# Eight-core metaformer: late token weights of both mixtures through memory, with smaller edits in attention and in the channel stage

## The chip, the cores and the metric

One Trainium2 chip, eight cores, one image on each; every core holds all the weights. The time is device microseconds of the slowest core. TensorE (PE) does the matrix products, VectorE (DVE), ScalarE (ACT) and GpSimd (POOL) the rest, and SyncE (SP) issues transfers.

## What is computed

Each image is 128 channels by 256 pixels. The four parts, each added to its input:

```
x = x + attention(layernorm_c(x))     # 8 heads, 16 keys sampled bilinearly at learned offsets
t = t + mixture0(layernorm_t(t))      # t: 256 tokens x 128
x = x + channels(layernorm_c(x))      # softmax over d d' + e e' (d: max, e: mean over pixels)
t = t + mixture1(layernorm_t(t))

def mixture(x):                       # 8 experts, hidden size 512, all of them computed
    comb = two largest gates' weights per token, 0 for the rest     # 256 x 8
    for e in range(8):
        out += comb[:, e:e+1] * (gelu(x @ W1[e] + b1[e]) @ W2[e] + b2[e])
```

## The kernel before

One instruction list per engine, written out by hand, with semaphores between them. An engine works its own list strictly in order, so the order of the list is a schedule. Stages: `attention()`, `experts(0)`, `channels()`, `experts(1)`.

**Split products.** Products are in fp32r, with each operand split into a high part (rounded) and a low part (the remainder), and three products for each: high x high, low x high, high x low (`three`, L445). Weights arrive as 16 loads of 512 KB into a ring of six (`raw`, L318, issued by SP when both pieces of the load six back are split). A load has two pieces. High pieces of experts 0 to 4 of mixture 0 are copied by ScalarE (`weights_hi`, L580), the others come by eleven casting transfers from POOL's queue (L960). Low pieces are made by VectorE (L714, five) and POOL (L955, 27).

**Mixture (`experts(n)`).** The 32 hidden tiles go in 17 units: fifteen of two tiles, two of one. For each unit TensorE makes `hidden(u)`, ScalarE the gelu (L652), ScalarE or VectorE the high part `hh` (`UNIT_HI`, a or d; L661, L895), VectorE the low part `hl` (L897), and TensorE `output(u)` into bank pY[e % 2]. TensorE's order is hidden 0 to 3, and then for k = 0 to 16: output(k), hidden(k+4). output(k) waits for the low part of unit k. The first output of expert e also waits for `prod` of expert e-2, and weighing e waits for POOL's sum of e-2.

**Token weights.** The weights are per token, and the outputs have tokens in the free dimension, so each expert's row of `comb` must lie in all 128 partitions (`cb`). In mixture 0 TensorE makes that with transposes of a broadcast column, four for a pair of experts (`token_weights(i)`, L526), and ScalarE copies a pair from its bank (L646). `SPREAD_AT` says behind which k of TensorE's list a pair stands, and `CB_AT` behind which k of ScalarE's. The transposes use the banks pA and pB in turn. In mixture 1 only the first pair goes that way. For the others `turned_weights` turns `comb` into 8 rows (L533), ScalarE copies them (`comb_t`, L680), and SP writes them to memory and reads them back broadcast over the partitions (L321, L325). VectorE weighs expert e behind unit k = 3 + 2e (`weigh`, L911: prod = (pY + b2) * cb), and POOL adds up (L980).

**End of mixture 0 and channel stage.** VectorE adds the sum of expert 6 (L928), weighs expert 7 and adds it (L932, `x_moe`). TensorE turns acc and the last product into the banks of the next norm (L417, L420). Then: statistics (L721, L723), the root on POOL (L965), centring, the mean of each channel as a column (L429, L625), turned into a row over a transpose (L434) and scaled by ScalarE (L628), the maximum (L807) turned likewise (L436), the scores (L811), the exponential (L630), and the weights `wde` (L818). `keep_clock` has TensorE make idle products (L338).

**Attention.** Offsets go through a tanh to distances (L754 in x, L601 in y on ScalarE). L758 takes the absolute value as max(d, -d), L761 cuts it to near = min(d, 1) - 1, and L762 multiplies x and y to `smp`. L988 on POOL adds the bias to x. L773 and L774 split the gate weights.

```
 82  SPREAD_AT = ([1, 1, 4, 6], [1])
 83  CB_AT = ([3, 3, 7, 9], [3])
498          last = ... three(pY ...)          # output(u), behind wait_ge(lo_done, K + 1)
642          act.wait_ge(cb_mm, n * E // 2 + i + 1)
646          fn(flat(cb[:, 2 * i:2 * i + 2]), (bank, other)[i % 2][:], ACT.Copy).then_inc(cb_sb, 1)
```

Of the kernel before, what the change touches and what calls it, by code (L numbers as in the profile page):

```python
# [22 lines left out]
P = 128  # L23
# [23 lines left out]
COL = {}  # L47
_at = 0
for _name, _n in (("wq", P), ("ident", P), ("group", HEADS), ("w_off1", 1), ("b_off1", 1),
# [22 lines left out]
HI_PIECES = dict(dist=2, samples=2, x1t=3, xh=1, cb=2)  # L72
# [5 lines left out]
KEEP = dict(start=12, offsets=7, samples=4, kv=1, softmax=7, norm=7, input=2, outer=6, first=1, q=1)  # L78
# [3 lines left out]
SPREAD_AT = ([1, 1, 4, 6], [1])  # L82
CB_AT = ([3, 3, 7, 9], [3])
TURNED_AT = 1
ROW_PARTS = ((2, 5), (5, E))
# [3 lines left out]
           "aaaadadaddadadaaa")  # L89
# [15 lines left out]
def metaformer(nc, x, xt, params, weights_in, out):  # L105
    ctx = ExitStack()
    with ctx:
# [145 lines left out]
        rows_in = [sem(f"rows_in{i}") for i in range(len(ROW_PARTS))]  # L253
# [3 lines left out]
        acc_most, moe_done = sem("acc_most"), sem("moe_done")  # L257
# [50 lines left out]
        def _(sp):  # L308
            sp.dma_start(xt_in[:], xt).then_inc(xt_in_done, 16)
            sp.wait_ge(xt_in_done, 16)  # L310
            for e in range(2 * E):
                if e == 1:
                    sp.dma_start(x_c[:], x).then_inc(x_in, 16)
                if e >= RAW:

                    for i in (2 * (e - RAW), 2 * (e - RAW) + 1):
                        sp.wait_ge(*split_off(i))
                sp.dma_start(raw[:, e % RAW, :], weights_in[e // E, e % E]).then_inc(w_in[e % RAW], 16)  # L318
            sp.wait_ge(prod_done, E)
            sp.wait_ge(comb_t_sb, 1)  # L320
            sp.dma_start(rows, comb_t[:]).then_inc(rows_out, 16)  # L321
            sp.wait_ge(rows_out, 16)
            for (a, b), done in zip(ROW_PARTS, rows_in):
                one = rows[a:b].rearrange("(o e) x -> o (e x)", o=1)
                sp.dma_start(flat(cb[:, a:b]), one.to_broadcast([P, (b - a) * PIX])).then_inc(done, 16)  # L325
# [6 lines left out]
        def _(pe):  # L332
# [79 lines left out]
            def channels():  # L412

                pe.wait_ge(cb_sb, E // 2)
# [35 lines left out]
            def experts(n):  # L450
# [9 lines left out]
                def hidden(u):  # L460
# [8 lines left out]
                    if u == UNITS - 2:  # L469
                        pe.wait_ge(cb_sb, E // 2 + n)  # L470
                        if n == 1:
                            pe.wait_ge(comb_t_sb, 1)
# [44 lines left out]
                def token_weights(i):  # L517
# [3 lines left out]
                    if i >= 2:  # L521
                        pe.wait_ge(cb_sb, n * E // 2 + i - 1)
                    to = (bank, other)[i % 2]
# [17 lines left out]
                for k in range(UNITS):  # L541
# [6 lines left out]
                    if n == 1 and k == TURNED_AT:  # L548
# [12 lines left out]
        def _(act):  # L561
# [72 lines left out]
            def experts(n):  # L634
# [6 lines left out]
                def token_weights(i):  # L641
                    act.wait_ge(cb_mm, n * E // 2 + i + 1)
# [3 lines left out]
                    fn(flat(cb[:, 2 * i:2 * i + 2]), (bank, other)[i % 2][:], ACT.Copy).then_inc(cb_sb, 1)  # L646
# [16 lines left out]
                for k in range(UNITS):  # L663
# [33 lines left out]
        def _(dve):  # L697
# [34 lines left out]
            def attention():  # L732
# [25 lines left out]
                link(stt(dist[:, 1:], dist[:, 1:], -1.0, dist[:, 1:], ALU.mult, ALU.max))  # L758
# [302 lines left out]
```

## Time and profile before

| | |
|---|---|
| runs | 88.9, 89.24, 89.27 us; median 89.24 |
| profiled execution | 88.26 us; span of its slowest core 86.4, of the others 85.9 to 86.4 |
| granted clock | 0.993 to 1.000 on all cores |
| busy | PE 77.9 us (90%), DVE 60.6, ACT 59.7, POOL 52.1 |
| chain that ended last | PE 62%, DVE 13%, POOL 7%, issue 6%, ACT 5%, DMA 3% |
| DMA | 15.86 MB, 183 GB/s over the span |

The span runs from the first to the last instruction of a core; about 2 us lie around it. The chain goes back from the last instruction to what released each one. Times of rows are from the span's start. PE's busy time counts idle products too, and matmuls overlap, so the start of the next one is what counts. Attention lasts until 21.7, mixture 0 until 47.5, the channel stage until 57.9, and mixture 1 to the end.

### The profile page before, as it was taken

How to read it: one execution, taken by the hardware profiler on the slowest of the kernel's cores; microseconds unless marked ns; L12 is line 12 of the kernel's file. 1: busy time of each engine (PE TensorE's matmuls, PEld its weight loads, DVE VectorE, ACT ScalarE, POOL GpSimd, SP SyncE). 2: the span in 40 equal slices, each digit the busy share in tenths (PEclk: the TensorE clock that was granted, in tenths of full speed). 3: DMA queues.
4: the chain of work that ended last, by engine and by line, in shares of the span. 5: the costliest groups of instructions: out<-in, count | busy, mean ns of one | idle time of the engine just before them, and what ended most of it. 6: DMA issues, size and time to landing. Idle time of an engine off the chain costs nothing.

```text
span 86.4 us, 1683 instructions; the slowest of 8 cores (85.9 to 86.4 us)
## 1 busy us (share of the span) xinstructions
PE 77.9 (90%) x546; PEld 63.7 (74%) x546; DVE 60.6 (70%) x171; ACT 59.7 (69%) x140; POOL 52.1 (60%) x60
## 2 busy tenths in 40 slices
PE   5987958989999999999999999789999799999950
PEld 2334535453899989999999743539999699999940
DVE  1252589857887736669988836638885899989790
ACT  4215895793799999999699023635999984976800
POOL 1030020658968897999986095693039999994300
PEclk9999999999999999999999999999999999999999
DMA  0329999989999999999999960600000292000001
GB/s 6 127 55 292 230 336 309 281 334 301 245 298 290 282 336 290 353 345 339 354 305 309 349 263 19 226 17 8 0 0 4 25 249 101 0 0 0 0 0 61
DMA packets 4920, 15.86 MB, mean 183 GB/s; under 512 B 552, under 2 KB 1200, under 8 KB 4912
## 3 DMA queue, kind: packets, MB, share of 16 engines
q1 hardware_dynamic: 3040, 9.58, 35.0%
q0 software_dynamic: 1584, 5.77, 23.0%
q10 hardware_dynamic: 288, 0.41, 1.6%
q8 instruction: 4, 0.07, 0.3%
q14 instruction: 4, 0.03, 0.2%
HBM read 15.62 MB, written 0.14 MB: 182 GB/s over the span
## 4 chain that ended last, share of the span: by engine, by line
PE 62%; DVE 13%; POOL 7%; issue 6%; ACT 5%; DMA 3%; DVEq 0%; POOLq 0%; ACTq 0%
PE pY L446 8%; PE pY L448 7%; PE pY L447 7%; PE pH L446 7%; PE pH L447 7%; PE pH L448 7%; DMA xt_in<-in_xt 3%; POOL wl L955 3%; PE pH L338 3%; POOL rstd L965 2%; DVE hl L897 2%; PE pB L526 2%; DVE xn L730 1%; POOL wh L960 1%; PE pH L478 1%
## 5 line engine op out<-in xcount | busy, mean ns | idle before, releaser
L955 POOL TENSOR_TENSOR wl<-raw,wh 128x512 fp32r<-128x512 f32 x27 | 34.2, 1289 | 12.0 <-DVE comb L885 4.8
L652 ACT ACTIVATE pH<-pH,par 128x256 f32<-128x256 f32 x60 | 24.0, 450 | 4.8 <-PE pH L448 3.2
L897 DVE TENSOR_TENSOR hl<-pH,hh 128x512 fp32r<-128x512 f32 x30 | 20.4, 690 | 6.8 <-ACT hh L661 5.0
L446 PE MATMUL pY<-hh,wh 128*128 128x256 f32 x64 | 18.7, 292 | 0.7 <-DVE hl L897 0.7
L338 PE MATMUL pH<-idle 128*128 128x512 bf16 x64 | 18.1, 419 | 0.9 <-DVE idle L934 0.9
L448 PE MATMUL pY<-hl,wh 128*128 128x256 f32 x64 | 18.0, 281 | 0.0
L447 PE MATMUL pY<-hh,wl 128*128 128x256 f32 x64 | 17.9, 279 | 0.0
L446 PE MATMUL pH<-xh,wh 128*128 128x256 f32 x56 | 16.0, 285 | 0.0
L447 PE MATMUL pH<-xh,wl 128*128 128x256 f32 x56 | 15.8, 282 | 0.0
L448 PE MATMUL pH<-xl,wh 128*128 128x256 f32 x56 | 15.8, 282 | 0.0
L661 ACT ACTIVATE hh<-pH 128x512 fp32r<-128x512 f32 x20 | 12.0, 598 | 1.7
L446 PEld LDWEIGHTS pY<-hh,wh 128*128 128x128 f32 x64 | 12.1, 189 | 1.2 <-issue 1.1
L338 PEld LDWEIGHTS pH<-idle 128*128 128x128 bf16 x64 | 7.0, 111 | 7.6 <-issue 2.7
L447 PEld LDWEIGHTS pY<-hh,wl 128*128 128x128 f32 x64 | 12.1, 189 | 0.0
L448 PEld LDWEIGHTS pY<-hl,wh 128*128 128x128 f32 x64 | 12.0, 188 | 0.0
L448 PEld LDWEIGHTS pH<-xl,wh 128*128 128x128 f32 x56 | 10.6, 190 | 0.0
L447 PEld LDWEIGHTS pH<-xh,wl 128*128 128x128 f32 x56 | 10.6, 190 | 0.0
L446 PEld LDWEIGHTS pH<-xh,wh 128*128 128x128 f32 x56 | 10.6, 189 | 0.0
L980 POOL TENSOR_TENSOR acc<-acc,prod 128x256 f32<-128x256 f32 x10 | 7.5, 746 | 2.6 <-DVE prod L911 2.4
L911 DVE SCALAR_TENSOR_TENSOR prod<-pY,par,cb 128x256 f32<-128x256 f32 x16 | 7.6, 478 | 0.8 <-PE pY L448 0.4
L965 POOL TENSOR_TENSOR rstd<-mv,half 128x2 f32<-128x2 f32 x4 | 2.9, 713 | 8.6 <-DVE mv L723 8.6
L895 DVE CAST hh<-pH 128x512 fp32r<-128x512 f32 x10 | 6.9, 686 | 0.7 <-ACT pH L652 0.6
(209 smaller groups left out, 110.6 us busy)
## 6 DMA issues: line engine op xcount, KB each, us to landing
raw<-in_weights SPq DMA_DIRECT2D x16, 512.0 KB, 8.7
wh<-in_weights POOLq DMA_DIRECT2D x11, 512.0 KB, 15.4
cb<-comb_rows SPq DMA_DIRECT2D x2, 384.0 KB, 4.9
par<-in_params ACTq DMA_DIRECT2D x1, 249.5 KB, 6.4
par<-in_params ACTq DMA_DIRECT2D x1, 152.0 KB, 3.1
xt_in<-in_xt SPq DMA_DIRECT2D x1, 128.0 KB, 2.9
x_c<-in_x SPq DMA_DIRECT2D x1, 128.0 KB, 6.6
out<-x_moe SPq DMA_DIRECT2D x1, 128.0 KB, 1.7
```

The source lines that it names most:

```text
L338: mm(pH[1][:], idle[:].to_broadcast([P, P]), idle[:].to_broadcast([P, 4 * P]), start=True, stop=True)
L446: mm(bank, hi, mh, start=first, stop=False)
L447: mm(bank, lo, mh, start=False, stop=False)
L448: return mm(bank, hi, ml, start=False, stop=last)
L652: last = fn(one, one, ACT.Gelu, bias=col(f"b1_{n}")[:, t:t + 1])
L661: fn(ring(hh, K), unit_bank(u), ACT.Copy).then_inc(hi_act, 1)
L895: nc.vector.tensor_copy(ring(hh, K), unit).then_inc(hi_dve, 1)
L897: tt(ring(hl, K), unit, ring(hh, K).bitcast(F32), ALU.subtract).then_inc(lo_done, 1)
L911: stt(prod[:, e % 2], pY[e % 2][:, 0:PIX], col(f"b2_{n}")[:, e:e + 1], cb[:, e], ALU.add, ALU.mult)\
L955: tt(w_rows(wl, i), raw_rows(i), w_rows(wh, i).bitcast(F32), ALU.subtract).then_inc(w_lo["pool"], 1)
L965: tt(rstd[:], mv[:, :, 1], half[:], ALU.pow).then_inc(root_done, 1)
L980: tt(acc[:], (resid[n] if e == 0 else acc)[:], prod[:, e % 2], ALU.add).then_inc(acc_done, 1)
```

## The change

1. Mixture 0 gets its weights of experts 4 to 7 through memory as well. TensorE makes two pairs (behind k=1 and k=4) and the turned rows (behind k=1, ahead of the first pair) instead of four pairs; ScalarE copies comb_t behind k=3 and the pairs behind k=3 and k=5. SP writes and reads the rows back right behind load 9. Two weight pieces of ScalarE move from k=3 to k=2 and k=3.
2. Absolute value of the x distances by clearing the sign bit; the x part is cut ahead of the wait for y; POOL's bias addition waits for `smp`; the gate split moves behind the copy of attT.
3. The last product of mixture 0 is weighed per token tile; its sum `x_moe` moves to POOL behind the root; TensorE turns `x_moe` behind the maximum's row. The mean row is a product of `xn` with a broadcast 1/256. Idle products there: 4 instead of 6.
4. In mixture 1 the high part of unit 3 moves from ScalarE to VectorE.

```diff
-HI_PIECES = dict(dist=2, samples=2, x1t=3, xh=1, cb=2)
+HI_PIECES = dict(dist=2, samples=2, x1t=3, xh=1, gelu=(0, 0, 1, 1))
-SPREAD_AT = ([1, 1, 4, 6], [1])
-CB_AT = ([3, 3, 7, 9], [3])
+SPREAD_AT = ([1, 4], [1])
+CB_AT = ([3, 5], [3])
+CB_COPIES = len(CB_AT[0])
-ROW_PARTS = ((2, 5), (5, E))
+ROW_PARTS = (((4, E),), ((2, 5), (5, E)))
+ROWS_AFTER_LOAD = 9
-           "aaaadadaddadadaaa")
+           "aaaddadaddadadaaa")
...
+            def rows_through_memory(n):
+                sp.wait_ge(comb_t_sb, n + 1)
+                sp.dma_start(rows, comb_t[:]).then_inc(rows_out, 16)
+                sp.wait_ge(rows_out, 16 * (n + 1))
+                for (a, b), done in zip(ROW_PARTS[n], rows_in[n]):
+                    one = rows[a:b].rearrange("(o e) x -> o (e x)", o=1)
+                    sp.dma_start(flat(cb[:, a:b]), one.to_broadcast([P, (b - a) * PIX])).then_inc(done, 16)
...
                 sp.dma_start(raw[:, e % RAW, :], weights_in[e // E, e % E]).then_inc(w_in[e % RAW], 16)
+                if e == ROWS_AFTER_LOAD:
+                    rows_through_memory(0)
             sp.wait_ge(prod_done, E)
...
+            rows_through_memory(1)
...
-                pe.wait_ge(prod_done, E)
                 for t in range(TT):
+                    pe.wait_ge(*((last0_done, 1), (prod_done, E))[t])
                     mm(x2t[t], tile(prod[:, (E - 1) % 2], t), ident, start=False, stop=True).then_inc(x2t_mm, 1)
-                pe.wait_ge(moe_done, 1)
-                for t in range(TT):
-                    mm(x3t[t], tile(x_moe[0], t), ident, start=True, stop=False)
...
-                pe.wait_ge(mean_done, 1)
-                transpose(pH[2][:, 0:P], de[:, 1:2].to_broadcast([P, P]), ident).then_inc(mean_row_mm, 1)
+                for t in range(TT):
+                    last = mm(pH[2][:, 0:P], per_pixel[:].to_broadcast([P, P]), xn[:, t], start=t == 0, stop=t == TT - 1)
+                last.then_inc(mean_row_mm, 1)
                 pe.wait_ge(max_done, 1)
                 transpose(pA[:, 0:P], de[:, 0:1].to_broadcast([P, P]), ident).then_inc(max_mm, 1)
+                pe.wait_ge(moe_done, 1)
+                for t in range(TT):
+                    mm(x3t[t], tile(x_moe[0], t), ident, start=True, stop=False)
...
-                    if i >= 2:
-                        pe.wait_ge(cb_sb, n * E // 2 + i - 1)
+                    if i == 1:
+                        pe.wait_ge(comb_t_sb, 1)
...
-                    if n == 1 and k == TURNED_AT:
+                    if k == TURNED_AT:
                         turned_weights()
...
-                    act.wait_ge(cb_mm, n * E // 2 + i + 1)
+                    act.wait_ge(cb_mm, n * CB_COPIES + i + 1)
...
-                    if n == 0 and k == CB_AT[n][0]:
-                        weights_hi(HI_PIECES["cb"])
-                    if n == 1 and k == CB_AT[n][0]:
-                        act.wait_ge(comb_t_mm, 1)
+                    if n == 0 and k < len(HI_PIECES["gelu"]):
+                        weights_hi(HI_PIECES["gelu"][k])
+                    if k == CB_AT[n][0]:
+                        act.wait_ge(comb_t_mm, n + 1)
+                        if n == 1:
+                            act.wait_ge(rows_out, 16)
                         fn(comb_t[:], other[0:E, 0:PIX], ACT.Copy).then_inc(comb_t_sb, 1)
...
-                link(stt(dist[:, 1:], dist[:, 1:], -1.0, dist[:, 1:], ALU.mult, ALU.max))
+                link(ts(dist[:, 1:].bitcast(U32), dist[:, 1:].bitcast(U32), 0x7FFFFFFF, None, ALU.bitwise_and))
+                ts(near[:, 1:], dist[:, 1:], 1.0, 1.0, ALU.min, ALU.subtract)
                 dve.wait_ge(dist_done, 1)
-                link(ts(near[:], dist[:], 1.0, 1.0, ALU.min, ALU.subtract))
+                link(ts(near[:, 0], dist[:, 0], 1.0, 1.0, ALU.min, ALU.subtract))
...
-                    if n == 0 or e < 2:
-                        dve.wait_ge(cb_sb, n * E // 2 + e // 2 + 1)
+                    if e < ROW_PARTS[n][0][0]:
+                        dve.wait_ge(cb_sb, n * CB_COPIES + e // 2 + 1)
...
-                weigh(E - 1)
-                dve.wait_ge(acc_most, n + 1)
-                dve.wait_ge(prod_done, (n + 1) * E)
-                tt(x_moe[n][:], acc[:], prod[:, (E - 1) % 2], ALU.add).then_inc(moe_done, 1)
+                if n == 0:
+                    dve.wait_ge(y_mm, LAST_OF[E - 1] + 1)
+                    for t in range(TT):
+                        stt(tile(prod[:, 1], t), tile(pY[1], t), col("b2_0")[:, E - 1:E], tile(cb[:, E - 1], t),
+                            ALU.add, ALU.mult).then_inc((last0_done, prod_done)[t], 1)
...
+            pool.wait_ge(smp_done, 1)
             tt(xb[:], x_c[:], col("b_out").to_broadcast([P, PIX]), ALU.add).then_inc(xb_done, 1)
...
             root(2)
+            pool.wait_ge(acc_most, 1)
+            pool.wait_ge(prod_done, E)
+            tt(x_moe[0][:], acc[:], prod[:, (E - 1) % 2], ALU.add).then_inc(moe_done, 1)
```

## Rows read from the trace of the kernel before

**Rows 1.** Timeline of PE in mixture 0: start, us, instruction, idle time before it.

```profile
32.14 0.36 PE L446 MATMUL pY<-hh,wh 128*128 128x256 f32 x1 [0.17 <-DVE hl L897]
...
33.64 0.60 PE L526 MATMUL pA<-par,comb 128*128 128x128 f32 x4
...
35.50 0.28 PE L446 MATMUL pY<-hh,wh 128*128 128x256 f32 x1
...
36.93 0.60 PE L526 MATMUL pB<-par,comb 128*128 128x128 f32 x4
```

**Rows 2.** Timeline of DVE in mixture 0: low parts of units 4 and 6, expert 4.

```profile
31.31 0.69 DVE L897 TENSOR_TENSOR hl<-pH,hh 128x512 fp32r<-128x512 f32 x1 [1.39 <-PE pY L448]
...
34.09 0.69 DVE L897 TENSOR_TENSOR hl<-pH,hh 128x512 fp32r<-128x512 f32 x1 [0.31 <-ACT hh L661]
...
41.71 0.47 DVE L911 SCALAR_TENSOR_TENSOR prod<-pY,par,cb 128x256 f32<-128x256 f32 x1
```

**Rows 3.** Windows of 2 us: busy us of each engine, granted clock, DMA share, GB/s.

```profile
40.00:42.00 2.00, 2.00 (x19) 2.00 (x18) 1.97 (x4) 1.46 (x4) 2.00 (x3) 1.00 1.05 346
```

**Rows 4.** Timeline in attention, of DVE and POOL: the distances and the bias addition.

```profile
9.85 0.72 DVE L758 SCALAR_TENSOR_TENSOR dist<-dist 128x256 f32<-128x256 f32 x1
10.60 0.36 DVE L761 TENSOR_SCALAR dist<-dist 128x384 f32<-128x384 f32 x1
10.99 0.42 DVE L762 TENSOR_TENSOR smp<-dist 128x256 f32<-128x256 f32 x1
...
9.61 0.67 POOL L988 TENSOR_TENSOR xb<-x_c,par 128x256 f32<-128x256 f32 x1 [4.14 <-DMA x_c<-in_x]
```

**Rows 5.** Timeline of ACT in mixture 0, from unit 3's activation to unit 6.

```profile
27.52 1.16 ACT L580 ACTIVATE wh<-raw 128x512 fp32r<-128x512 f32 x2
...
29.22 0.59 ACT L646 ACTIVATE cb<-pB 128x512 f32<-128x512 f32 x1
29.70 0.82 ACT L652 ACTIVATE pH<-pH,par 128x256 f32<-128x256 f32 x2
...
32.00 0.60 ACT L661 ACTIVATE hh<-pH 128x512 fp32r<-128x512 f32 x1
32.49 0.81 ACT L652 ACTIVATE pH<-pH,par 128x256 f32<-128x256 f32 x2
33.39 0.60 ACT L661 ACTIVATE hh<-pH 128x512 fp32r<-128x512 f32 x1
```

**Rows 6.** SP's transfers: loads 9 and 11, then the rows (landing from issue).

```profile
L318 SPq DMA_DIRECT2D raw<-in_weights x1: 328/328/328, 28.6 to 28.6; - x1
...
DMA to landing us min/median/max: 8.8/8.8/8.8
...
L318 SPq DMA_DIRECT2D raw<-in_weights x1: 327/327/327, 37.2 to 37.2; - x1
...
DMA to landing us min/median/max: 8.1/8.1/8.1
...
65.24 0.35 SPq L321 DMA_DIRECT2D comb_rows<-comb_t  x1
66.66 0.82 SPq L325 DMA_DIRECT2D cb<-comb_rows  x2
...
DMA to landing us min/median/max: 4.9/5.2/5.5
```

**Rows 7.** Timeline of PE in the channel stage.

```profile
47.63 0.46 PE L417 MATMUL pA<-par,acc 128*128 128x128 f32 x2
...
48.15 0.41 PE L420 MATMUL pA<-par,prod 128*128 128x128 f32 x2
...
52.22 0.32 PE L436 MATMUL pA<-par,de 128*128 128x128 f32 x1 [0.21 <-DVE de L807]
```

**Rows 8.** Chain of waits in mixture 1: start, us, what.

```profile
64.75 0.45 PE pB L526 x4
65.23 0.60 ACT cb L646
```

More of the change, by code:

```diff
@@ L76 @@
 POOL_LO_WINDOW = ((3, 2, 2, 2, 2, 0), (3, 2, 2, 2, 0, 0))
-KEEP = dict(start=12, offsets=7, samples=4, kv=1, softmax=7, norm=7, input=2, outer=6, first=1, q=1)
+KEEP = dict(start=12, offsets=7, samples=4, kv=1, softmax=7, norm=7, input=2, outer=4, first=1, q=1)
 LEAD = 4
 TAIL_AT = 11
-SPREAD_AT = ([1, 1, 4, 6], [1])
-CB_AT = ([3, 3, 7, 9], [3])
+SPREAD_AT = ([1, 4], [1])
+CB_AT = ([3, 5], [3])
+CB_COPIES = len(CB_AT[0])
 TURNED_AT = 1
-ROW_PARTS = ((2, 5), (5, E))
+ROW_PARTS = (((4, E),), ((2, 5), (5, E)))
+ROWS_AFTER_LOAD = 9
 WEIGH_AFTER = 3
 UNIT_HI = ("aaadaaaaaddadaaaa",
-           "aaaadadaddadadaaa")
+           "aaaddadaddadadaaa")
 UNIT_HI_ON = [{"a": "act", "d": "dve"}[letter] for letter in "".join(UNIT_HI)]
@@ L252, in metaformer @@
         comb_t_mm, comb_t_sb, rows_out = sem("comb_t_mm"), sem("comb_t_sb"), sem("rows_out")
-        rows_in = [sem(f"rows_in{i}") for i in range(len(ROW_PARTS))]
+        rows_in = [[sem(f"rows_in{n}_{i}") for i in range(len(ROW_PARTS[n]))] for n in range(2)]
         h_mm, gelu_done, hi_act, hi_dve, lo_done = (sem("h_mm"), sem("gelu_done"), sem("hi_act"), sem("hi_dve"),
@@ L318, in _ @@
                 sp.dma_start(raw[:, e % RAW, :], weights_in[e // E, e % E]).then_inc(w_in[e % RAW], 16)
+                if e == ROWS_AFTER_LOAD:
+                    rows_through_memory(0)
             sp.wait_ge(prod_done, E)
[L320 to L325, printed above, removed]
+            rows_through_memory(1)
             sp.wait_ge(moe_done, 2)
@@ L412, in channels @@
             def channels():
[L414 removed]
+                pe.wait_ge(cb_sb, CB_COPIES)
                 pe.wait_ge(acc_most, 1)
@@ L520, in token_weights @@
                     pe.wait_ge(comb_done, n + 1)
-                    if i >= 2:
-                        pe.wait_ge(cb_sb, n * E // 2 + i - 1)
-                    to = (bank, other)[i % 2]
+                    if i == 1:
+                        pe.wait_ge(comb_t_sb, 1)
+                    to = (bank, other)[i]
                     for e in range(2 * i, 2 * i + 2):
@@ L641, in token_weights @@
                 def token_weights(i):
-                    act.wait_ge(cb_mm, n * E // 2 + i + 1)
+                    act.wait_ge(cb_mm, n * CB_COPIES + i + 1)
                     if n == 1:
                         act.wait_ge(prod_done, 2 * i + 2)
-                    fn(flat(cb[:, 2 * i:2 * i + 2]), (bank, other)[i % 2][:], ACT.Copy).then_inc(cb_sb, 1)
+                    fn(flat(cb[:, 2 * i:2 * i + 2]), (bank, other)[i][:], ACT.Copy).then_inc(cb_sb, 1)
                 def activate(u):
@@ L797, in attention @@
                 nc.vector.tensor_copy(tile(attT, 1), pH[0][:, 0:P]).then_inc(attT1_sb, 1)
+                dve.wait_ge(par_in, 16)
+                gates = par[:, COL["gate0"][0]:COL["gate1"][1]].rearrange("p (l e) -> p l e", l=2)
+                link(nc.vector.tensor_copy(gate_parts[:, :, 0], gates))
+                tt(gate_parts[:, :, 1], gates, gate_parts[:, :, 0].bitcast(F32), ALU.subtract).then_inc(dve_const, 1)
                 statistics(1, x1t)
@@ L901, in weigh @@
                     dve.wait_ge(y_mm, n * UNITS + LAST_OF[e] + 1)
-                    if n == 0 or e < 2:
-                        dve.wait_ge(cb_sb, n * E // 2 + e // 2 + 1)
+                    if e < ROW_PARTS[n][0][0]:
+                        dve.wait_ge(cb_sb, n * CB_COPIES + e // 2 + 1)
                     else:
-                        for (a, b), done in zip(ROW_PARTS, rows_in):
+                        for (a, b), done in zip(ROW_PARTS[n], rows_in[n]):
                             if a <= e < b:
@@ L928, in experts @@
                 tt(acc[:], acc[:], prod[:, (E - 2) % 2], ALU.add).then_inc(acc_most, 1)
-                weigh(E - 1)
-                dve.wait_ge(acc_most, n + 1)
-                dve.wait_ge(prod_done, (n + 1) * E)
-                tt(x_moe[n][:], acc[:], prod[:, (E - 1) % 2], ALU.add).then_inc(moe_done, 1)
+                if n == 0:
[3 more added lines that the diff above has]
+                            ALU.add, ALU.mult).then_inc((last0_done, prod_done)[t], 1)
+                else:
+                    weigh(E - 1)
+                    dve.wait_ge(acc_most, n + 1)
+                    dve.wait_ge(prod_done, (n + 1) * E)
+                    tt(x_moe[1][:], acc[:], prod[:, (E - 1) % 2], ALU.add).then_inc(moe_done, 1)
             nc.vector.memset(idle[:], 0.0).then_inc(idle_ready, 1)
```

14 lines of the change are left out of this document (5 added, 9 removed).

## The prediction

> **What bounds the kernel now.** I read the cores first (all eight alike, at the full granted clock), then the chain of waits, then the timeline of each engine between 20 and 48 us, then the DMA issues with their landing. The chain runs through TensorE for most of the span. In each mixture TensorE alternates the product of unit k and the hidden layer of unit k+4 without a gap, as in the stretch of [rows 1], where 33.64 follows 32.14 by exactly the work of one product and one hidden unit. So in a mixture an edit counts if it takes products away, or if another engine hands over late. Two things decide handing over. ScalarE works its queue in order and is about 0.7 us ahead: the low part of unit 6 starts at 34.09, is done some 0.7 later [rows 2], and its product starts at 35.50 [rows 1]. And the DMA engines are full: a share of 1.05 between 40 and 42 us [rows 3]. In attention and in the channel stage one small operation waits for another, so there each step counts by itself.
>
> My sum is made against the profiled execution (88.26 us, span 86.4), and its difference is put on the median of the runs, 89.24.
>
> **Attention: -0.3.** The absolute value of the distances is one 0.72 instruction (L758), then 0.36 for 384 elements (L761), then the product at 10.99 [rows 4]. L758 becomes a one-input instruction over 256 elements. By L761's rate it takes at most 0.36, and I take 0.30. The cut to 1.0 is split into 256 and 128 elements, and the second starts before the first has ended; both together I put at 0.50 where L761 took 0.36. With gaps of 0.03, 1.14 us (9.85 to 10.99) become about 0.85. At least, the bit operation runs at L762's 0.42 and the split costs as much, which leaves nothing; at most -0.45. The trace has no bitwise operation, hence both ends. A rule agrees on the size: the Trainium skill (Vector Engine (DVE) Microarchitecture Reference, "Points that are easy to get wrong") says a scalar_tensor_tensor with two SBUF sources that aren't bf16 runs at half rate. L758's 0.72 beside L762's 0.42 fits it. The bias addition on POOL (0.67, [rows 4]) moves behind the samples and meets the next remainder of VectorE; its readers are products behind the attention scores, and its cover is that whole stage. The gate split goes behind the copy of attT, where VectorE waits for TensorE: nothing. All later weight loads of attention start 0.3 earlier too.
>
> **Mixture 0, up to product 4: -0.15 (part of the next term).** Product 4 began at 32.14, behind hl4 (31.31) and, before that, ScalarE. Between units 3 and 4 ScalarE had two weight pieces (1.16) and two copies, one each 0.48 [rows 5]. Now one copy (0.48) is replaced by comb_t's, which has half its elements: between 0.24 and 0.48, and I take 0.35. The pieces are only spread over k=2 and k=3.
>
> **Mixture 0, unit 5: +1.53, the -0.15 in it.** This is the step that I think decides. The second pair's products stand in TensorE's order behind hidden unit 8 (k=4): it was the third pair before, at 33.64, 0.60 long [rows 1]. Its copy stood at k=7 of ScalarE; now the second pair's copy stands at k=5, right behind hh5. ScalarE was through with hh5 at 32.49, when the next activation began [rows 5]. The copy must wait for products that end at 34.24, now 34.09. Behind it in ScalarE's queue stands everything of unit 6. From the end of the products: 0.03 to the copy, 0.48 to the next activation (29.22 to 29.70), 0.90 from there to hh6 (32.49 to 33.39) [rows 5], 0.70 to hl6 (34.09), 0.83 from a low part to its product (31.31 to 32.14) [rows 1, 2]. That is 2.94: product 6 at 37.03 instead of 35.50, all in the clock of before; attention's 0.3 comes off at the end. TensorE has only product 5 and hidden unit 9 to do in between (done at 35.3), so it stands still for about 1.7 us.
>
> **Rest of mixture 0: -0.28.** The fourth pair's products at 36.93 [rows 1] are gone: 0.43 with the switch to them. Their copy on ScalarE goes too, but that engine only catches up with what it lost. VectorE comes through the same hole late, and it is full there (1.97 of 2.00 us between 40 and 42, [rows 3]), so I give back 0.15: it can't catch up at units 9 and 10, whose high parts are its own. So mixture 0 ends 1.53 - 0.43 + 0.15 = 1.25 later. Bounds: +1.1 (VectorE not the limit) to +1.5 (the removed products no gain, as an engine behind them is the limit there).
>
> **Rows through memory in mixture 0: +0.6.** Weighing expert 4 was at 41.71 [rows 2]; with VectorE 1.5 later and attention 0.3 earlier it is due at 42.9. The row write is issued just behind load 9 on the same queue, since comb_t is ready at about 28.8 (the first copy started 0.48 ahead of the second's 29.22; comb_t takes that place and some 0.37, less attention's 0.3). Load 9 was issued at 28.6 and landed 8.8 later, at 37.4 [rows 6]; so now 37.1. With an empty queue, write and receipt took 65.24 to 66.66, 1.42, and the read back 4.9 to 5.5 for 384 KB. Behind load 9 the write adds between 0 and 1.42; I take 0.7, since its own start is overlapped. For the read back of 512 KB: loads 10 and 11 together, two of this size, took from 37.4 to 45.3 (issued 37.2, landed 8.1 later), 4 us each beside the cast queue; with a start of 1.7 I take 5.7. It lands at 43.5, 0.6 late. In low: 37.1 + 0 + 4.9 = 42.0, nothing late. In high: 37.1 + 1.4 + 8.8 = 47.3, 4.4 late. While VectorE waits there, unit 12's parts stand behind it, then TensorE: the wait counts in full, as TensorE's lead of 0.7 is used up by the step before. The Trainium skill (DMA: Bandwidth & Descriptors, "Queues, rings and completion order") says that descriptors of one queue are consumed in ring order on each DMA engine. Load 11 agrees: issued just before load 9 landed, with load 10 ahead of it, it took 8.1 for a size whose own part is 4 [rows 6]. By that rule the write lands behind 37; without it the write would be out by about 30.5 and this term zero, which is the first rival below. Load 10 now leaves behind the rows, and the later ones behind it; the first reader of load 10 is POOL in the channel stage, which is the cover for that.
>
> **Channels: 0.** Splitting the last product by token tile could save 0.1 to 0.2 on VectorE, but TensorE is not waiting for it last: it turns acc from 47.63, four passes of 0.11 to 0.2, and the product's tile follows at 48.15 with no gap [rows 7]. The sum x_moe leaves VectorE, whose statistics wait for TensorE anyway. On POOL it stands behind the root, so the root isn't late; two pieces shift by 0.73 into slack ahead of wde. The mean row by a product drops a hop over ScalarE, but the scores wait last for the maximum (L436 at 52.22, [rows 7]). Bounds -0.2 to +0.2.
>
> **Mixture 1: 0.** Unit 3's high part moves to VectorE, which frees 0.5 of ScalarE. But the chain there runs TensorE's token products (64.75, 0.45) into the copy at 65.23 [rows 8]: ScalarE would only wait sooner. Bounds -0.4 to +0.2.
>
> **Sum:** -0.3 + 1.25 + 0.6 + 0 + 0 = +1.55: 89.8 in the profiled execution's terms, 90.8 for the median.
>
> **Rivals.**
> - *Only ScalarE's wait* (rows land in time, because the write isn't held behind load 9 or is read back quickly): -0.3 + 1.25: 90.2. For it: the idle-queue times of [rows 6]. Against: the shares of [rows 3]. 0.22.
> - *Rows very late:* the read back takes as long as loads did, 8.8 us, and weighing expert 4 waits for 47.3: -0.3 + 1.25 + 4.4, 94.6; half of that wait gives 92.4. Its place is VectorE at k=11. It decides once the landing is past 45. 0.15.
> - *Faster (the other side):* ScalarE reaches the second copy no earlier than its products. The place is k=5. It would need ScalarE to be at hh5 1.6 us later against TensorE than [rows 1, 5] have it; then the pair costs nothing, the removed products give 0.43, product 4 gives 0.15, attention 0.3, and the rows must land by 41.4. 89.24 - 0.9 = 88.3. Against it: hh4 must be done before product 4, and one product, one hidden unit and 0.60 of token products stand between, while ScalarE has just one unit. 0.12.
> - *It cancels:* part of the wait is given back where now "issue" gaps of VectorE are, so that the result is within 0.5% (about what a measurement of this kernel tells from no change): 0.06.
>
> The forecast itself has 0.45, with a range of its own from 90.3 to 92. The range 89.2 to 93.0 leaves out the faster case, half of the cancelling one and the upper end of the late rows, 0.12 + 0.03 + 0.05. Faster 0.12, same 0.06, slower 0.82.
>
> **What would show it.** In the new profile: an idle time of ScalarE of about 1.6 us before the second cb copy, released by L526, and of TensorE before product 6, released by the low part; an idle time of VectorE before the weighing of expert 4, released by the DMA, with the read back issued after 37; L758 at 0.3; the L436 to scores path unchanged. The forecast is wrong if ScalarE's copy finds its products ready, or if mixture 0 doesn't last a good microsecond longer than before.

## The result

| | after | before | |
|---|---|---|---|
| median of the runs | 95.25 us (93.99 to 95.5) | 89.07 us (88.83 to 89.27) | ratio 1.0659 [1.0581, 1.0737] |
| profiled execution, span of the slowest core | 95.17, 93.3 | 88.26, 86.4 | +6.9 |
| granted clock of a core | 0.959 to 0.982 | 0.993 to 1.000 | |

The 95.5 counts as a run in the chip's slow state, and the ratio leaves it out.

It was 90.8 in the forecast, with 93.0 as the upper end: slower, as forecast, but by four times as much (6.2 us against 1.55). The difference of the spans is cut into stages at the first high part of x (xh, 20.97 after, 21.26 before), the end of mixture 0's last product, the second xh (64.98 after, 57.55 before) and the end:

| stage | forecast | measured |
|---|---|---|
| attention, to the first xh | -0.3 | -0.29 |
| mixture 0, to the end of its last product | +1.85 | +7.60 |
| channels, to the second xh | 0 | +0.12 |
| mixture 1, to the end | 0 | -0.53 |

### The profile after

The timeline of ScalarE, TensorE and VectorE on the slowest core (start, us, instruction, idle time before it), for what [rows 1, 2, 5] show of before:

```profile
33.73 0.60 ACT L651 ACTIVATE cb<-pB 128x512 f32<-128x512 f32 x1 [1.69 <-PE pB L531]
```

```profile
33.09 0.60 PE L531 MATMUL pB<-par,comb 128*128 128x128 f32 x4
36.66 0.36 PE L452 MATMUL pY<-hh,wh 128*128 128x256 f32 x1 [1.54 <-DVE hl L906]
...
45.39 0.28 PE L454 MATMUL pB<-xl,wh 128*128 128x256 f32 x1
49.34 0.55 PE L452 MATMUL pY<-hh,wh 128*128 128x256 f32 x1 [3.68 <-DVE hl L906]
49.70 0.41 PE L453 MATMUL pY<-hh,wl 128*128 128x256 f32 x1
...
54.39 0.41 PE L454 MATMUL pY<-hl,wh 128*128 128x256 f32 x1
54.60 0.63 PE L424 MATMUL pA<-par,acc 128*128 128x128 f32 x2
```

```profile
35.82 0.69 DVE L906 TENSOR_TENSOR hl<-pH,hh 128x512 fp32r<-128x512 f32 x1 [2.60 <-ACT hh L666]
...
41.74 1.29 DVE L906 TENSOR_TENSOR hl<-pH,hh 128x512 fp32r<-128x512 f32 x2
47.39 0.48 DVE L920 SCALAR_TENSOR_TENSOR prod<-pY,par,cb 128x256 f32<-128x256 f32 x1 [4.36 <-issue]
```

The wait at k=5 is all there: ScalarE stood 1.69 us for the second pair, and product 6 began at 36.66 where [rows 1] have 35.50, behind the low part that started at 35.82. Then VectorE stood 4.36 us ahead of weighing expert 4 ("issue": no engine released it), the low parts stood behind that, and TensorE stopped at about 45.5 for 3.8 us.

SP's queue, with the landing of the read back from its issue, for [rows 6]:

```profile
28.30 0.33 SPq L328 DMA_DIRECT2D raw<-in_weights  x1
28.68 0.63 SPq L313 DMA_DIRECT2D comb_rows<-comb_t  x1
37.41 0.34 SPq L317 DMA_DIRECT2D cb<-comb_rows  x1
...
DMA to landing us min/median/max: 9.9/9.9/9.9
```

The write was issued right behind load 9, which landed 8.8 us after its issue, at 37.1, and the write's receipt came at 37.4 (forecast 37.8). The read back then took 9.9 us and not 5.7: 37.4 + 9.9 is 47.3, and at 47.39 VectorE goes on. What the DMA queues moved in the two stretches behind the issue, 38 to 40 us and 40 to 44 us (queue, packets, MB, time of its packets as a share of 16 DMA engines' time; packets overlap, so a share can pass 100%):

```profile
q0 software_dynamic: 189, 0.69, 114.4%
...
q0 software_dynamic: 199, 0.71, 58.7%
q1 hardware_dynamic: 74, 0.30, 41.9%
```

q1 is SP's queue, q0 the one of POOL's casting transfers. Nothing of q1 moved from 38 to 40, and only 0.30 MB in the next 4 us. Its first packets came after 41.4, 4.0 us behind the issue.

The windows of 4 us show the last part (busy us of PE, PEld, DVE, ACT and POOL, then the granted clock, the DMA share and GB/s):

```profile
40.00:44.00 4.00, 4.00 (x34) 3.84 (x34) 2.97 (x5) 3.23 (x8) 4.00 (x5) 1.00 1.01 254
44.00:48.00 4.00, 1.67 (x15) 1.46 (x13) 0.61 (x2) 2.54 (x7) 0.85 (x2) 1.00 1.01 292
48.00:52.00 4.00, 2.66 (x12) 2.69 (x13) 3.50 (x7) 0.98 (x2) 2.41 (x3) 0.58 0.88 304
52.00:56.00 4.00, 4.00 (x23) 3.99 (x22) 1.61 (x5) 0.89 (x2) 0.23 (x1) 0.56 0.48 162
```

After the stop the granted clock is 0.58 and 0.56, near the lower of the two levels (1.2 of 2.4 GHz). The products from 49.70 to 54.39 are 0.213 us apart, where 0.119 stood before the stop: 22 intervals by 0.094 are 2.1 us, with the first and the last product about 2.3.

So the 7.60 of mixture 0 are: to the end of hidden unit 16 (45.5 against 44.5 of before) 1.0, with attention's 0.3 put back 1.3; the stop 3.8; the lowered clock 2.3; and 0.2 that no row names.

### The profile page after: what moved, and what is told of

Its sections match the earlier page's. It is cut to its first block, busy times and chain, and to the rows that moved or that the text cites. A ratio compares the mean times of both kernels' runs of the same rounds, so it can differ in the third digit from the quotient of the medians.

```text
span 93.3 us, 1675 instructions; the slowest of 8 cores (91.6 to 93.3 us)
## 1 busy us (share of the span) xinstructions
PE 79.5 (85%) x541; PEld 65.8 (71%) x541; DVE 60.8 (65%) x173; ACT 58.6 (63%) x138; POOL 53.2 (57%) x61
## 4 chain that ended last, share of the span: by engine, by line
PE 53%; issue 14%; DVE 11%; POOL 10%; ACT 5%; DMA 3%; DVEq 0%; POOLq 0%; ACTq 0%
PE pY L452 8%; PE pH L452 7%; PE pH L453 6%; PE pY L454 6%; PE pH L454 6%; PE pY L453 6%; POOL wl L970 4%; POOL rstd L980 3%; DMA xt_in<-in_xt 3%; PE pH L345 2%; DVE xn L737 2%; POOL acc L995 2%; ACT pH L657 2%; DVE hl L906 2%; ACT cb L651 1%
## 5 line engine op out<-in xcount | busy, mean ns | idle before, releaser
L452 PE MATMUL pY<-hh,wh 128*128 128x256 f32 x64 | 20.0, 312 | 5.8 <-DVE hl L906 5.7
L454 PE MATMUL pY<-hl,wh 128*128 128x256 f32 x64 | 19.0, 297 | 0.0
L453 PE MATMUL pY<-hh,wl 128*128 128x256 f32 x64 | 19.0, 296 | 0.0
L345 PE MATMUL pH<-idle 128*128 128x512 bf16 x62 | 17.2, 411 | 0.9 <-DVE idle L949 0.9
L452 PEld LDWEIGHTS pY<-hh,wh 128*128 128x128 f32 x64 | 13.2, 206 | 6.8 <-issue 4.9
L453 PEld LDWEIGHTS pY<-hh,wl 128*128 128x128 f32 x64 | 13.2, 207 | 0.0
L454 PEld LDWEIGHTS pY<-hl,wh 128*128 128x128 f32 x64 | 13.1, 205 | 0.0
L666 ACT ACTIVATE hh<-pH 128x512 fp32r<-128x512 f32 x19 | 11.4, 599 | 1.6
L904 DVE CAST hh<-pH 128x512 fp32r<-128x512 f32 x11 | 7.5, 686 | 0.8 <-ACT pH L657 0.7
## 6 DMA issues: line engine op xcount, KB each, us to landing
cb<-comb_rows SPq DMA_DIRECT2D x1, 512.0 KB, 10.2
```

Of the source, the lines that this page charges most:

```text
L345: mm(pH[1][:], idle[:].to_broadcast([P, P]), idle[:].to_broadcast([P, 4 * P]), start=True, stop=True)
L452: mm(bank, hi, mh, start=first, stop=False)
L453: mm(bank, lo, mh, start=False, stop=False)
L454: return mm(bank, hi, ml, start=False, stop=last)
L666: fn(ring(hh, K), unit_bank(u), ACT.Copy).then_inc(hi_act, 1)
L904: nc.vector.tensor_copy(ring(hh, K), unit).then_inc(hi_dve, 1)
```

## The experiments

Twelve kernels, each timed with the kernel before on the same chip; a ratio is always to that. In us, 0.01 of a ratio is 0.89.

The granted clock limits what a ratio can tell. The kernel before had 0.97 on average in the timings beside eleven of the twelve, and 1.00 beside the last; it took 89.4 us on chip 2 with the one and 88.3 on chip 2 with the other. Eight of the eleven had 0.95 to 0.97 as well. The run with idle products, the one with the rows behind load 8 and the one with another source for the read back had 0.99 to 1.00. By those two times (an estimate) such a difference can be worth 1.1 us or 0.012 of a ratio, so for these three the traces carry the argument and the ratios only go along with them.

### The other edits alone

```diff
 # the changed kernel with mixture 0's token weights, SP's order and ScalarE's pieces as before
-CB_AT = ([3, 5], [3])
+CB_AT = ([3, 3, 7, 9], [3])
...
-ROWS_AFTER_LOAD = 9
+ROWS_AFTER_LOAD = None
...
```

> The changed kernel without its part 1: mixture 0 has its four pairs, copies and weight pieces where they were before; the edits in attention, in the channel stage and at unit 3 of mixture 1 stay. Theory (the loss is all in part 1, the rest gains 0.3 us in attention and 0 to 0.5 in mixture 1): 88.3 to 88.8 us beside about 89.1 before. Rival (the channel edits or POOL's moved additions cost too): 89.1 or more, with the root or wde later than before.

Measured 0.9926 [0.9904, 0.9949], 0.66 us faster. All the loss, and some 0.7 more, lies in part 1 of the change.

### ScalarE's second copy alone, and unit 3's letter alone

```diff
 # the kernel before
-CB_AT = ([3, 3, 7, 9], [3])
+CB_AT = ([3, 3, 5, 9], [3])
```

> The kernel before with one number changed: the third copy stands behind k=5 of ScalarE instead of k=7, nothing through memory. It prices the step that the prediction called decisive, without the rows. Theory: ScalarE waits about 1.6 us for the products of the pair, TensorE stands about 1.7 us before product 6, and the total is +1.2 to +1.5, about 90.4 us. Rival (the slack of the later units takes it up): within 0.3 of before.

Measured 1.0151 [1.0107, 1.0195], +1.35 us; the forecast step had +1.53 with 0.15 in it for product 4. The timeline shows the same pair of waits as in the changed kernel, 1.69 and 1.54 there:

```profile
34.34 0.60 ACT L646 ACTIVATE cb<-pA 128x512 f32<-128x512 f32 x1 [1.68 <-PE pA L526]
```

```profile
37.27 0.36 PE L446 MATMUL pY<-hh,wh 128*128 128x256 f32 x1 [1.54 <-DVE hl L897]
```

```diff
 # the kernel before, UNIT_HI of mixture 1
-           "aaaadadaddadadaaa")
+           "aaaddadaddadadaaa")
```

> The kernel before with one letter changed: the high part of unit 3 of mixture 1 on VectorE. Before, VectorE started unit 4's high part 0.45 us after its gelu had ended with nothing in the trace that held it, and TensorE stood 0.5 for it. Theory A (the gap hangs on the order of the instructions there, and the letter removes it): 0.3 to 0.5 us faster, 88.8. Theory B (the letter is neutral, as the prediction had it, and the gap went for another reason, as the shorter list ahead of it): within 0.1 of before.

Measured 0.9956 [0.9938, 0.9974], -0.39 us: the -0.53 of mixture 1 are mostly this one letter. In its trace mixture 1 is 0.59 shorter than in the kernel before (28.26 us from the second xh to the end, against 28.85). Its timeline of VectorE has the high part of unit 4 behind a wait of 0.21, in the kernel before 0.58:

```profile
67.86 0.69 DVE L895 CAST hh<-pH 128x512 fp32r<-128x512 f32 x1 [0.21 <-ACT pH L652]
```

### ScalarE's copy at k=7 in the changed kernel

```diff
-CB_AT = ([3, 5], [3])
+CB_AT = ([3, 7], [3])
```

> The changed kernel with the second pair's copy behind k=7 instead of k=5, so ScalarE doesn't wait. Theory (in the changed kernel ScalarE's wait lies under the later wait for the rows, since VectorE stands until the read back lands, 47.4, whatever came before): under 0.4 us gained, 94.8 to 95.3, though the same number costs 1.4 us where nothing goes through memory. It can even be longer still, as TensorE then stands for longer and the clock falls earlier. Rival (both waits count in full): 93.9.

Measured 1.0679 [1.0645, 1.0713], no different from the changed kernel. ScalarE's copy (34.46) finds its products ready, and VectorE then stands longer for the rows, 6.01 instead of 4.36:

```profile
46.99 0.48 DVE L920 SCALAR_TENSOR_TENSOR prod<-pY,par,cb 128x256 f32<-128x256 f32 x1 [6.01 <-issue]
```

A wait of 1.5 us that is worth 1.35 alone is worth nothing while a later one ends in the same place.

### The clock

```diff
 # TensorE's list of mixture 0, ahead of output(12)
+                    if n == 0 and k == 12:
+                        keep_clock(16, 3)
...
```

> The changed kernel with 16 idle products of TensorE (3.5 us) ahead of product 12 of mixture 0, into the free bank pH3, inside the time in which it stood still. Nothing else is changed. Theory (standing still costs the clock as well: 24 products that started 0.21 us apart instead of 0.12): granted clock 1.0 throughout, mixture 0 ends 2.0 to 2.4 us earlier, about 93.0 us. Rival (the products were slow for another reason, as the DMA traffic): no change, 95.2, and 0.21 us between starts as before.

Measured 1.0472 [1.0435, 1.0508], 1.7 us faster than the changed kernel by the ratios, though the read back took 11.3 us on its slowest core, VectorE waited longer (5.16) and ScalarE's wait stayed (1.69). The windows of that kernel:

```profile
44.00:48.00 4.00, 4.00 (x26) 2.52 (x25) 0.00 (x0) 2.42 (x6) 0.65 (x1) 1.00 0.98 294
48.00:52.00 4.00, 3.03 (x20) 2.20 (x19) 3.93 (x8) 1.02 (x2) 1.81 (x3) 1.00 0.92 321
52.00:56.00 4.00, 3.88 (x26) 2.59 (x24) 2.97 (x10) 0.85 (x2) 1.62 (x3) 1.00 0.45 165
```

Its product 12 and the first turn of acc:

```profile
49.99 0.36 PE L452 MATMUL pY<-hh,wh 128*128 128x256 f32 x1 [0.97 <-DVE hl L908]
...
53.33 0.46 PE L424 MATMUL pA<-par,acc 128*128 128x128 f32 x2
```

TensorE's own work stopped for longer than in the changed kernel, but the idle products stood in the hole and the clock stayed at 1.00. From product 12 to the turn of acc it took 3.34 us where the changed kernel took 5.26 (49.34 to 54.60): the lowered clock is a cost of its own, of 1.9 us in this stretch.

### Why the read back took 10 us

Four runs ask this. First, the rows written one load earlier:

```diff
-ROWS_AFTER_LOAD = 9
+ROWS_AFTER_LOAD = 8
```

> The changed kernel with the rows' transfers ahead of load 9 instead of behind it (ROWS_AFTER_LOAD 8). Theory A (ring order: the write is held by the load ahead of it, 8.7 us): the read back is issued at about 32 instead of 37.4, lands 10 us later at about 42.5, VectorE's wait is under 0.5, the clock stays, and only ScalarE's wait is left: about 90.3 us. Theory B (the read back gets through only when the cast queue has run dry, at 42 to 44, whenever it was issued): landing at 45 to 47, 93 to 95 us.

Measured 1.0133 [1.0092, 1.0175]. The read back was issued 3.4 earlier, at 34.03, took 10.8, and VectorE's wait shrank to 1.81 and TensorE's second stop to 1.13, after which its clock stayed at 1.00 from 44 to 52. So 3.4 us earlier gave 4.7 us: 2.55 of the stop (3.68 less 1.13), and the clock's 2.3 with it.

```profile
44.96 0.49 DVE L920 SCALAR_TENSOR_TENSOR prod<-pY,par,cb 128x256 f32<-128x256 f32 x1 [1.81 <-issue]
```

Second, five of the nine casting transfers that POOL issues at 20 to 25 us moved to behind its sum of expert 4:

```diff
-POOL_CASTS = dict(softmax=2, norm1=9)
+POOL_CASTS = dict(softmax=2, norm1=4, late=5)
...
                     tt(acc[:], (resid[n] if e == 0 else acc)[:], prod[:, e % 2], ALU.add).then_inc(acc_done, 1)
+                    if n == 0 and e == 4:
+                        weights_hi(POOL_CASTS["late"])
```

> The changed kernel, but five of the eleven casting transfers (experts 3 to 7 of mixture 1) are issued behind POOL's sum of expert 4 of mixture 0 instead of at 20 to 25 us, so the cast queue is empty from about 37 on. Theory A (the read back is starved by the backlog of the cast queue): it is issued at 37.4 as before and lands 4 to 6 us later, at 42 to 43.5; VectorE's wait is under 1, the clock stays: about 90.3 us. Theory B (a source of one row for 128 partitions is slow to read by itself while eight cores run): landing stays at 46 or later, 93.5 to 95.

Measured 1.0322 [1.0293, 1.035], between the two. The trace of its slowest core parts them. SP's queue, and both queues from 36 to 42 us:

```profile
36.80 0.34 SPq L317 DMA_DIRECT2D cb<-comb_rows  x1
...
DMA to landing us min/median/max: 5.2/5.2/5.2
```

```profile
q1 hardware_dynamic: 215, 0.79, 52.4%
q0 software_dynamic: 5, 0.01, 0.4%
```

With q0 empty the same 512 KB took 5.2 us (4.0 to 7.0 over the eight cores, where the changed kernel has 9.5 to 10.2), and its first packets came 2.0 us behind the issue, not 4.0. VectorE weighed expert 4 with no wait:

```profile
43.04 0.47 DVE L920 SCALAR_TENSOR_TENSOR prod<-pY,par,cb 128x256 f32<-128x256 f32 x1
```

That is the forecast's number, under a condition that the forecast didn't set. What this kernel lost instead stands on POOL and VectorE:

```profile
44.86 0.74 POOL L995 TENSOR_TENSOR acc<-acc,prod 128x256 f32<-128x256 f32 x1
45.55 2.70 POOL L975 DMA_DIRECT2D wh<-in_weights  x5
48.22 0.79 POOL L995 TENSOR_TENSOR acc<-acc,prod 128x256 f32<-128x256 f32 x1
48.91 1.31 POOL L970 TENSOR_TENSOR wl<-raw,wh 128x512 fp32r<-128x512 f32 x1
```

```profile
49.11 1.40 DVE L937 TENSOR_TENSOR acc<-acc,prod 128x256 f32<-128x256 f32 x1 [1.00 <-POOL acc L995]
```

Five issues of 0.54 each stand ahead of POOL's last sum. Third, the same five behind that sum (`e == 5`):

> The changed kernel with five casts issued behind POOL's last sum of mixture 0 (in the run with late casts they stood ahead of that sum). Theory A (of the 2.9 us that the run with late casts lost, ScalarE's wait is 1.4 net of the other edits' gain or so, and the five casts ahead of POOL's last sum are the rest): 90.0 to 90.4, and VectorE's last sum waits for POOL under 0.3. Theory B (the read back costs more than its wait in that run too): 91 or more.

Measured 0.9993 [0.9955, 1.0032]: the five issues' place was worth 2.9 us, and with ScalarE's wait still in (1.36 ahead of product 6) the kernel is level with before. The expectation was 0.9 too high: it left out part of what is gained elsewhere. By the separate terms, +1.35 (copy alone), -0.66 (other edits alone) and -0.43 (fourth pair, priced in the forecast) make +0.26, ratio 1.003, at the upper end of the interval.

Fourth, the source of the read back. A broadcast reads one row of 4 KB 128 times; here it reads 128 different rows of the weights, so the outputs' token weights of experts 4 to 7 in mixture 0 are other numbers:

```diff
-                    sp.dma_start(flat(cb[:, a:b]), one.to_broadcast([P, (b - a) * PIX])).then_inc(done, 16)
+                    if n == 0:
+                        sp.dma_start(flat(cb[:, a:b]), weights_in[1, 7][:, 0:(b - a) * PIX]).then_inc(done, 16)
+                    else:
+                        sp.dma_start(flat(cb[:, a:b]), one.to_broadcast([P, (b - a) * PIX])).then_inc(done, 16)
```

> The changed kernel, but in mixture 0 the read back of 512 KB takes 128 different rows of the weights as its source instead of one row of token weights for all partitions; same size, queue, place and wait. It leaves out the token weights of experts 4 to 7 of mixture 0. Theory A (backlog of the cast queue): landing as before, 9 to 10.5 us after issue, at about 47. Theory B (the repeated source is what is slow): 3 us or more sooner, 92 us or less.

Measured 1.0415 [1.0371, 1.046], from two executions. The landing went from 9.9 to 8.2 (medians over the cores; 7.4 to 9.0 now, 9.5 to 10.2 in the changed kernel), and VectorE's wait on the slowest core to 3.08. Both queues there from 40 to 44 us:

```profile
q0 software_dynamic: 218, 0.79, 63.0%
q1 hardware_dynamic: 146, 0.57, 38.3%
```

In the changed kernel q1 moved 0.30 MB in 41.9% of the engines' time, here 0.57 MB in 38.3%: in these windows a byte of the repeated row took 2.1 times the packet time. The start is not what changed: on that core q1's first packets still came 3.4 us behind the issue. TensorE's second stop goes from 3.2 to 4.1 us on the eight cores down to 0.7 to 2.5, 1.9 less on average. So both hold in part: beside the cast queue the repeated source costs 1 to 2 us, while with that queue empty the repeated source lands in 5.2. The cast queue is the larger part, 9.9 against 5.2.

### The attention edits alone

```diff
 # the kernel before; POOL's bias addition and the gate split stay where they are
-                link(stt(dist[:, 1:], dist[:, 1:], -1.0, dist[:, 1:], ALU.mult, ALU.max))
+                link(ts(dist[:, 1:].bitcast(U32), dist[:, 1:].bitcast(U32), 0x7FFFFFFF, None, ALU.bitwise_and))
+                ts(near[:, 1:], dist[:, 1:], 1.0, 1.0, ALU.min, ALU.subtract)
...
```

> The kernel before with the attention edits alone (sign bit cleared, near of the two distances ahead of the wait, near of the first behind it); the gate parts stay where they were. Theory A (the stage is worth the 0.3 us that the trace of after shows in it): 0.3 below the kernel before, ratio 0.996 to 0.998. Theory B (it is given back at the load of the first weights): no difference, ratio 0.999 to 1.001.

Measured 0.9977 [0.9939, 1.0014]: inconclusive, the interval holds both. Its trace says more. POOL and VectorE on the slowest core:

```profile
10.42 0.62 POOL L989 TENSOR_TENSOR xb<-x_c,par 128x256 f32<-128x256 f32 x1 [4.93 <-DMA x_c<-in_x]
```

```profile
9.82 0.29 DVE L758 TENSOR_SCALAR dist<-dist 128x256 uint32<-128x256 uint32 x1
...
10.61 0.72 DVE L763 TENSOR_TENSOR smp<-dist 128x256 f32<-128x256 f32 x1
```

The product, 0.43 in the changed kernel, took 0.72 here and ended 0.29 after POOL's bias addition, 11.33 against 11.04. In [rows 4] it is L758 that has 0.72, and it ends at 10.57, 0.29 after POOL's 9.61 + 0.67. The other seven cores of the kernel before, where that addition fell elsewhere, decide it; core 3:

```profile
9.68 0.43 DVE L758 SCALAR_TENSOR_TENSOR dist<-dist 128x256 f32<-128x256 f32 x1
```

L758 took 0.42 or 0.43 on all seven. Its 0.72 was a collision, not a price. On two of them, cores 0 and 5, the addition met the product instead, which took 0.71 and 0.80. And core 7 of this run shows that one input is no protection, since the bit operation, 0.29 on the others, took 0.61:

```profile
9.69 0.61 DVE L758 TENSOR_SCALAR dist<-dist 128x256 uint32<-128x256 uint32 x1
```

```profile
9.54 0.61 POOL L989 TENSOR_TENSOR xb<-x_c,par 128x256 f32<-128x256 f32 x1 [4.19 <-DMA x_c<-in_x]
```

### All parts, with three placements moved

```diff
-POOL_CASTS = dict(softmax=2, norm1=9)
+POOL_CASTS = dict(softmax=2, norm1=4, late=5)
-CB_AT = ([3, 5], [3])
+CB_AT = ([3, 7], [3])
-ROWS_AFTER_LOAD = 9
+ROWS_AFTER_LOAD = 8
...
+                    if n == 0 and e == 5:
+                        weights_hi(POOL_CASTS["late"])
```

> The changed kernel with three placements moved: five of POOL's casts issued behind POOL's last sum of mixture 0, the rows written behind load 8, ScalarE's second copy at k=7. Theory A (after's loss is ScalarE's wait, the read back behind the casts, and the lowered clock that follows the stop; nothing else): the read back lands before VectorE's product 4 asks for it, no engine waits there, and what is left is the gain of the other edits, 0.8 below the kernel before, with the fourth pair's removal (some 0.1 to 0.4 more): 88.2 to 88.8. Theory B (rows through memory cost something of their own, as 512 KB more on the 16 DMA engines that the loads then lack): 89.4 or more, with a load named in TensorE's or POOL's waits.

Measured 1.0068 [1.0034, 1.0101]: neither theory. The rows were in time and no load was late, but a new wait stood at the end of mixture 0. VectorE, then POOL:

```profile
46.23 2.53 DVE L937 TENSOR_TENSOR acc<-acc,prod 128x256 f32<-128x256 f32 x1
```

```profile
44.48 2.70 POOL L975 DMA_DIRECT2D wh<-in_weights  x5
47.15 1.32 POOL L970 TENSOR_TENSOR wl<-raw,wh 128x512 fp32r<-128x512 f32 x1
```

The sum ends 0.29 after POOL's rest weights, 48.76 against 48.47, as in the collisions above. TensorE waited 1.71 us for it. So the casts went behind the rest weights:

```diff
-                    if n == 0 and e == 5:
-                        weights_hi(POOL_CASTS["late"])
...
             weights_lo(POOL_LO["acc"])
+            weights_hi(POOL_CASTS["late"])
```

> The run h_rows_free with its five casts issued one step later, behind the rest weights that POOL makes at the end of mixture 0. In h_rows_free VectorE's sum of six experts (started 46.23) took 2.53 us, where 0.42 stands in the kernel before, and ended 0.3 us after those rest weights (47.15 to 48.47); TensorE waited 1.71 us for it. Theory A (the sum was held while POOL's rest weights ran): they now run at about 44.5 to 45.8, ahead of the sum, which takes about 0.42, TensorE's wait for it goes, and the ratio comes to 0.985 to 0.993. Theory B (the sum was held by the casts' issue, which now lies beside it too): it takes 2 us or more again and the ratio stays at 1.000 to 1.010.

Measured 0.9892 [0.9867, 0.9917]:

```profile
46.32 0.42 DVE L937 TENSOR_TENSOR acc<-acc,prod 128x256 f32<-128x256 f32 x1
```

```profile
44.75 1.29 POOL L970 TENSOR_TENSOR wl<-raw,wh 128x512 fp32r<-128x512 f32 x1
45.99 2.71 POOL L975 DMA_DIRECT2D wh<-in_weights  x5
```

The sum is back at 0.42, though the casts' issue lies beside it. This kernel does all that the change does and is the fastest of the study, 0.95 us below before by the ratio (medians 87.44 and 88.31). Its margin over the run without part 1 (0.9926) is 0.3 us; the two intervals overlap, so a gain from the rows through memory, such as the 0.43 that the fourth pair was priced at, is not shown. Against the changed kernel the three placements are worth 0.077 of the ratio, 6.8 us.

## Why the prediction was wrong

**Bound and method: right in part.** Stops began only where TensorE was handed its low parts late. But about 2 us were lost behind them, while it worked without a gap at a lower clock.

**Unit 5 and ScalarE's copy: right.** Forecast product 6 at 37.03 less attention's 0.3, 36.73; measured 36.66. Alone it costs 1.35. But it was called the step that decides, and in the changed kernel it decides nothing: without it the time is the same, as the run with the copy at k=7 shows.

**Rest of mixture 0: near.** Up to the end of hidden unit 16 the forecast was +1.25 and the rows give 1.3.

**Rows through memory, +0.6: the term that failed.** Every time in it up to the issue was right (37.8, measured 37.4). The read back was put at 5.7 us, by halving the 8.1 us of two loads, and took 9.9. That halving took a steady share beside the cast queue for granted. The share is not steady: in the kernel before, from 38 to 44 us, SP's queue moved 0.91 MB beside 1.11 MB of casts; in the changed kernel it had run dry while SP waited for the write's receipt, and it moved 0.30 MB from 38 to 44. So the casts had the engines first (0.69 MB in 38 to 40, and no packet of the read back until 41.4, of which 2.0 us of start are there with an empty cast queue too), and the run with late casts shows what they cost. The Trainium skill (DMA: Bandwidth & Descriptors, "Queues, rings and completion order") says that each DMA engine takes turns between the queues it has work for, a packet at a time. From 40 to 44 the packets stand 199 to 74, so this case doesn't show equal turns. The rival "rows very late" had the place and the size of the wait, 4.4 us until 47.3; measured 4.36 until 47.39. That it fits so closely is partly luck: it had the issue at 38.5 and a read back of 8.8, as long as a load's in a running queue, and they were 37.4 and 9.9. Neither the forecast nor this rival had the backlog in it. The rival was given 0.15, though the forecast's own bounds put the landing anywhere from 42.0 to 47.3, around a sum that had it 0.6 us late.

**The clock: left out.** Even that rival gave 94.6, and its half 92.4, with no term for what follows a stop. 3.8 us without work and a granted clock of 0.56 to 0.58 behind it: 2.3 us more by the spacing of the products, 1.9 us by the same stretch with idle products ahead of it, where the products wait a little for other engines. No row of the kernel before shows such a stop in a mixture, so the trace could not price it; the kernel's own idle products (`keep_clock`, L338) were the sign that there was one.

**Attention, -0.3: near in its sum, wrong in its reason.** The two slowest cores differ by 0.29 at the first xh, the medians of the eight cores by 0.5 (21.25 and 20.74), and cores of one execution by up to 0.6. L758's 0.72 was read as the price of a two-input instruction, and the half rate in the Trainium skill (Vector Engine (DVE) Microarchitecture Reference, "Points that are easy to get wrong") was said to agree. The seven other cores have 0.42 for the same instruction, no more than the product's 0.42 over as many elements, so no half rate shows. From L758's start to the product's start the cores without a collision go from 0.93 (9.68 to 10.61, core 3) to 0.79 (9.94 to 10.73): the bit operation saves 0.14. On the slowest core it was 1.14 (9.85 to 10.99), and the other 0.2 are the collision with POOL's bias addition. Moving that behind `smp`, which was costed at nothing, is what takes it away. The Trainium skill (SBUF — State Buffer, "Who interferes with whom") says that a VectorE instruction with two SBUF inputs contends with a GpSimd instruction that reads SBUF, and that the one which comes second waits until the first is through. Three of the four long two-input rows shown fit it: 0.72 twice, and 1.40 at 49.11 behind POOL's 48.91. The fourth started ahead of POOL's row, and is left open below, as is the one-input row of 0.61.

**Channels, 0: near,** +0.12. The mean's row became the last of the scores' inputs, which the forecast excluded: the scores, at 60.05, wait 0.58 for `mean_part`.

```profile
60.05 0.35 DVE L819 SCALAR_TENSOR_TENSOR scores_c<-pA,de,mean_part 128x128 f32<-128x128 f32 x1 [0.58 <-ACT mean_part L633]
```

**Mixture 1, 0: wrong by 0.5.** It was argued that ScalarE would only wait sooner for the token products. But VectorE's high part of unit 4 stood behind ScalarE too, and unit 3's letter shortens that: 0.39 by the ratio of the run with it alone, 0.59 by its trace.

## What to carry to other kernels

A transfer that starts into another queue's backlog is not priced by a transfer in a running queue: ask what is queued on the same DMA engines, from which issue, and move the backlog before moving the transfer. A stop of the matrix engine has a second price behind it, the clock, so a late input costs its wait and more, and 3.4 us of earlier issue can be worth 4.7. Before a duration becomes a price, read it on the other cores: one that varied there was a collision here, and the fix was the order of two engines, not a cheaper instruction.

## What the runs showed of the hardware

- VectorE's instructions with two inputs in SBUF ended 0.29 us after the POOL instruction beside them, in four places: 10.57 (0.72 instead of 0.42), 11.33 (0.72), 50.51 (1.40), 48.76 (2.53). An instruction with one input was also held, on core 7 of the run with the attention edits alone (0.61 instead of 0.29, ended 0.15 after POOL's). The cost can fall on POOL too: the bias addition behind `smp` took 1.09 at 11.33 in the changed kernel, where 0.61 stands without a neighbour. POOL's issue of casting transfers didn't hold the sum in two of the runs with late casts (0.42 at 48.27 and 46.32).
- What held the 2.53 us sum between 46.23 and POOL's row at 47.15 isn't settled. Six of the eight cores have 2.53 or 2.54; the other two, with the same 0.92 between the sum's start and POOL's, have 0.57 and 0.60. Starts of POOL's rows are rough.
- Read back of 512 KB on the slowest core: 5.1 to 6.5 us with the cast queue empty or nearly so (four kernels; 4.0 to 7.2 over all their cores), 9.7 to 11.3 beside it (four kernels; 8.6 to 11.3), and 9.0 there with a source that isn't repeated (7.4 to 9.0).
- The granted clock also fell with no stop ahead of it: in the run with three placements moved, where TensorE worked on from 24 to 47 us, the windows have 0.91 at 36 to 40 and 0.81 from 40 to 48; in the run with the casts behind the rest weights, whose order is the same there, they have 1.00. Six more runs have 0.81 in some window of mixture 0 or the channel stage, the kernel before with one letter changed (0.81 from 44 to 56) among them. The kernel before took 90.0 on the first one's chip and 88.31 on the second's. Why is open. A ratio doesn't always leave it out: beside the run with idle products and the one with the rows behind load 8, at 1.00, the kernel before had 0.97 on the same chip.
